# Layer-norm modulation as two VectorE passes, and another order of the first and last batch, in a fused linear-attention kernel

## The edit

- ScalarE's normalising pass of y and GpSimd's addition are gone. VectorE does (y - mean) * row0 (`centred`) as soon as the mean is there, and then value * rstd + row1 (`modulated`). GpSimd's chain for y has two small operations where it had five.
- First batch: x goes through statistics, root and normalisation in two pairs of tiles. The 16 small products of k's bias columns stand in two parts at other places of TensorE's order, and are done as their weight blocks arrive. On ScalarE, v's weights are split and scaled block by block in turn.
- The low parts of x of batch 2 are made by GpSimd and not VectorE; k's low parts of batch 1 come ahead of the low part of the output weights; the statistics of batch 3's x come later.
- In the last batches' ends the order on VectorE, TensorE, ScalarE and GpSimd differs: output products of batch 14 stand elsewhere, and the last tile's low part of h is made by VectorE.
- The transpose of a tile of h waits for that tile's output product of the batch before and no longer for all four.

The core of the diff:

```diff
+            def rstd_of_x0(pair):
+
+                lanes = slice(2 * pair, 2 * pair + 2)
+                pool.wait_ge(const_ready, 4)
+                pool.wait_ge(x0var_ready, 2 * pair + 2)
+                nc.gpsimd.tensor_tensor(x_rstd[:, lanes], x_var[:, lanes], half_power[:, lanes], ALU.pow).then_inc(xrstd_ready, 1)
+                pool.wait_ge(xrstd_ready, 2 * pair + 1)
+                nc.gpsimd.tensor_tensor(x_off[:, lanes], x_rstd[:, lanes], x_neg[:, lanes], ALU.mult).then_inc(xrstd_ready, 1)
...
             def rstd_of_y(lanes, count, chains):
                 pool.wait_ge(bv_ready, 1)
                 pool.wait_ge(ymv_ready, count)
                 nc.gpsimd.tensor_tensor(y_var[:, lanes], y_mv[:, lanes, 1], v_eps.to_broadcast([P, n]), ALU.add).then_inc(yvar_ready, 1)
-                nc.gpsimd.tensor_tensor(y_neg[:, lanes], y_mv[:, lanes, 0], minus_scale[:, lanes], ALU.mult).then_inc(yneg_ready, 1)
                 pool.wait_ge(yvar_ready, chains + 1)
-                nc.gpsimd.tensor_tensor(y_root[:, lanes], y_var[:, lanes], half_power[:, lanes], ALU.pow).then_inc(yroot_ready, 1)
-                pool.wait_ge(yroot_ready, chains + 1)
-                nc.gpsimd.tensor_tensor(y_rstd[:, lanes], y_root[:, lanes], x_scale[:, lanes], ALU.mult).then_inc(yrstd_ready, 1)
-                pool.wait_ge(yneg_ready, chains + 1)
-                nc.gpsimd.tensor_tensor(y_off[:, lanes], y_root[:, lanes], y_neg[:, lanes], ALU.mult).then_inc(yrstd_ready, 1)
-
...
-            def shifted(j, t):
-                pool.wait_ge(scaled_ready, NT * j + t + 1)
-                nc.gpsimd.tensor_tensor(yhat[:, t, :], yhat[:, t, :], mod_all[:, 1, :], ALU.add).then_inc(mod_ready, 1)
...
                 for t in range(NT):
                     q_low(0, t)
                 rstd_of_x(2)
+                pool.wait_ge(bias_loaded, 16 * 3)
+                residual(0)
+                for t in range(NT):
+                    x_low(2, t)
+                k_low(1, 0)
+                k_low(1, 1)
+                rstd_of_y(slice(0, NT), NT, 0)
+                k_low(1, 2)
+                k_low(1, 3)
                 weight_low("o", wo_raw, wo_hi, wo_lo, wolo_ready)
-                for f in range(NF):
-                    k_low(1, f)
             def body(i):
-                rstd_of_y(slice(0, NT), NT * i, i - 1)
-                for t in range(NT):
-                    shifted(i - 1, t)
+                if i > 1:
+                    rstd_of_y(slice(0, NT), NT * i, i - 1)
                 if i > 1:
                     for f in range(NF):
                         k_low(i, f)
                 for t in range(NT):
                     h_low(i - 1, t)
-                if i == 1:
-                    pool.wait_ge(bias_loaded, 16 * 3)
-                    residual(0)
-                elif i == B - 1:
-                    residual(i)
-                q_low(i, 0)
-                if i + 2 < B:
-                    rstd_of_x(i + 2)
-                for t in range(1, NT):
+                for t in range(NT):
+                    if i == B - 1 and t == 0:
+                        residual(i, (0, 1))
                     q_low(i, t)
...
             rstd_of_y(slice(0, 2), NT * (B - 1) + 2, B - 1)
+            h_low(B - 1, 0)
             rstd_of_y(slice(2, 4), NT * (B - 1) + 4, B)
-            for t in range(NT):
-                h_low(B - 1, t)
+            h_low(B - 1, 1)
+            h_low(B - 1, 2)
...
+            x_normalise(0, 0)
+            x_normalise(0, 1)
+            x0_high(0)
+            x0_high(1)
             cond_T = COND_BANK[:, 0:NE * B]
             act.wait_ge(cond_turned, 1)
             nc.scalar.activation(cond_tanh[:], cond_T, ACT.Tanh, scale=0.5).then_inc(condact_ready, 1)
             nc.scalar.activation(cond_half[:], cond_T, ACT.Copy, scale=0.5).then_inc(condact_ready, 1)
-            for t in range(NT):
-                x_normalise(0, t)
-            for t in range(NT):
-                x0_high(t)
+            x_normalise(0, 2)
+            x_normalise(0, 3)
+            x0_high(2)
+            x0_high(3)
...
-            def y_normalise(j, t):
-                if j == B - 1:
-                    act.wait_ge(yrstd_ready, 2 * j + 2 * (t // 2 + 1))
-                elif t == 0:
-                    act.wait_ge(yrstd_ready, 2 * j + 2)
-                nc.scalar.activation(yhat[:, t, :], yhat[:, t, :], ACT.Identity, scale=y_rstd[:, t:t + 1],
-                                     bias=y_off[:, t:t + 1]).then_inc(yhat_ready, 1)
...
-            for t in range(NT):
-                x_statistics(0, t)
-            x_moments(0)
+            def x0_pair(pair):
+                lanes = slice(2 * pair, 2 * pair + 2)
+                for t in (2 * pair, 2 * pair + 1):
+                    x_statistics(0, t)
+                dve.wait_ge(xstat_ready, 2 * pair + 2)
+                for t in (2 * pair, 2 * pair + 1):
+                    nc.vector.bn_aggr(x_mv[:, t, :], x_stats[:, t, :]).then_inc(xmv_ready, 1)
+                dve.wait_ge(xmv_ready, 2 * pair + 2)
+                nc.vector.tensor_scalar(x_var[:, lanes], x_mv[:, lanes, 1], EPS, X_SCALE ** -2, ALU.add, ALU.mult).then_inc(x0var_ready, 1)
+                nc.vector.tensor_scalar(x_neg[:, lanes], x_mv[:, lanes, 0], -1.0, None, ALU.mult).then_inc(x0var_ready, 1)
+
+            x0_pair(0)
             dve.wait_ge(rows_turned, 1)
             nc.vector.tensor_copy(par[:], SIDE_BANK[:, 0:NROW]).then_inc(par_ready, 1)
             nc.vector.tensor_copy(mask_col[:], SIDE_BANK[:, 64:64 + B * NT]).then_inc(maskcol_ready, 1)
             dve.wait_ge(maskcol_ready, 1)
             nc.vector.tensor_reduce(mask_top, mask_col[:], AX.X, ALU.max, apply_absolute_value=True).then_inc(maskcol_ready, 1)
+            x0_pair(1)
...
-            def scaled(j, t):
+            def centred(j, t):
+
                 if t == 0:
                     dve.wait_ge(mod_loaded, 16 * (j + 1))
-                dve.wait_ge(yhat_ready, NT * j + t + 1)
-                nc.vector.tensor_tensor(yhat[:, t, :], yhat[:, t, :], mod_all[:, 0, :], ALU.mult).then_inc(scaled_ready, 1)
+                dve.wait_ge(ymv_ready, NT * j + t + 1)
+                nc.vector.scalar_tensor_tensor(out=yhat[:, t, :], in0=yhat[:, t, :], scalar=y_mv[:, t, 0:1], in1=mod_all[:, 0, :],
+                                               op0=ALU.subtract, op1=ALU.mult).then_inc(centred_ready, 1)
+
+            def modulated(j, t):
+
+                dve.wait_ge(centred_ready, NT * j + t + 1)
+                dve.wait_ge(yrstd_ready, j + 1 if j < B - 1 else j + t // 2 + 1)
+                nc.vector.scalar_tensor_tensor(out=yhat[:, t, :], in0=yhat[:, t, :], scalar=y_rstd[:, t:t + 1], in1=mod_all[:, 1, :],
+                                               op0=ALU.mult, op1=ALU.add).then_inc(mod_ready, 1)
...
             def second_body():
+                centred(0, 0)
+                centred(0, 1)
                 v_out(1, 0)
-                for t in range(NT):
-                    x_low(2, t)
+                centred(0, 2)
+                centred(0, 3)
+                modulated(0, 0)
+                modulated(0, 1)
                 v_out(1, 1)
                 v_low(1, 0)
-                for t in range(NT):
-                    scaled(0, t)
+                modulated(0, 2)
+                modulated(0, 3)
                 v_out(1, 2)
                 v_low(1, 1)
                 v_out(1, 3)
                 v_low(1, 2)
                 silu(0, 0)
+                v_low(1, 3)
                 silu(0, 1)
                 q_out_max(1, 0)
                 silu(0, 2)
                 silu(0, 3)
-                v_low(1, 3)
                 q_out_max(1, 1)
                 q_out_max(1, 2)
                 q_total(1, 0)
                 q_total(1, 1)
                 k_inverse(1)
                 q_out_max(1, 3)
-                for t in range(NT):
-                    x_statistics(3, t)
-                x_moments(3)
                 tail(1)
             def body(i):
                 more = i + 1 < B
                 early, further = more and i > 1, i + 2 < B
+                centred(i - 1, 0)
+                centred(i - 1, 1)
                 k_out(i, 0)
+                centred(i - 1, 2)
+                centred(i - 1, 3)
                 if early:
                     x_low(i + 1, 0)
-                scaled(i - 1, 0)
                 k_out(i, 1)
+                k_biases(i, 0)
                 if early:
                     x_low(i + 1, 1)
-                k_biases(i, 0)
-                scaled(i - 1, 1)
-                scaled(i - 1, 2)
+                modulated(i - 1, 0)
+                modulated(i - 1, 1)
                 k_out(i, 2)
                 if early:
                     x_low(i + 1, 2)
-                scaled(i - 1, 3)
+                modulated(i - 1, 2)
                 k_out(i, 3)
                 k_biases(i, 1)
+                modulated(i - 1, 3)
                 if early:
                     x_low(i + 1, 3)
...
```

(205 more changed lines are left out.)

63 lines of the change are left out of this document (29 added, 34 removed).

## What the kernel has to compute

```python
xn = _ln(x, ln_w, ln_b)
q = xn @ Wq + bq
k = xn @ Wk + bk + (1.0 - src_mask) * -1000000.0
q = jax.nn.softmax(q.reshape(b, t, h, dh), axis=-1)
k = jax.nn.softmax(k.reshape(b, t, h, dh), axis=1)
v = ((xn @ Wv + bv) * src_mask).reshape(b, t, h, dh)
att = jnp.einsum('bnhd,bnhl->bhdl', k, v)
y = jnp.einsum('bnhd,bhdl->bnhl', q, att).reshape(b, t, d)
emb_out = (jax.nn.silu(emb) @ W_emb + b_emb)[:, None, :]
scale, shift = jnp.split(emb_out, 2, axis=2)
hh = _ln(y, ln2_w, ln2_b) * (1.0 + scale) + shift
hh = jax.nn.silu(hh) @ W_out + b_out
return x + hh
```

## The kernel as it stood

| Quantity | Before |
|---|---|
| Median of 3 executions | 832.83 us (830.2 to 835.94) |
| Profiled execution, its time | 831.27 us |
| Profiled execution, its span | 829.5 us |
| TensorE matmul busy | 784.2 us (95%) |
| VectorE busy | 716.8 us (86%) |
| ScalarE busy | 540.2 us (65%) |
| GpSimd busy | 479.8 us (58%) |
| TensorE's mean granted clock, share of full | 0.989 |
| Share of the chain that ended last: TensorE, VectorE | 69%, 18% |

### Profiler output for the unedited kernel

How to read it: one execution, slowest core, us unless ns; L and a number is a source line. 1 busy time by engine, 2 the same in 40 slices (tenths; PEclk the granted TensorE clock), 3 DMA queues, 4 the chain that set the end, 5 groups by cost and what they waited for, 6 DMA issues and landing times.

```text
span 829.5 us, 13718 instructions
## 1 busy us (share of the span) xinstructions
PE 784.2 (95%) x4761; PEld 402.2 (48%) x4761; DVE 716.8 (86%) x1332; ACT 540.2 (65%) x1232; POOL 479.8 (58%) x510
## 2 busy tenths in 40 slices
PE   4989888999999999999999999999999999999976
PEld 4445444454545545454454545445454545554442
DVE  5798999989899898988989898898889888987884
ACT  4478767576857667585757758675775868584651
POOL 1273766566555555755565565656656575556831
PEclk9999999999999999999999999999999999999998
DMA  9745668666777676656777866666877685483725
GB/s 321 267 85 120 168 115 178 124 161 148 114 166 154 168 142 172 128 139 149 142 163 147 171 128 153 144 130 166 152 167 128 154 149 123 112 163 77 128 52 152
DMA packets 292557, 122.71 MB, mean 148 GB/s; under 512 B 267820, under 2 KB 268536, under 8 KB 292488
## 3 DMA queue, kind: packets, MB, share of 16 engines
q1 hardware_dynamic: 292352, 121.74, 66.5%
q10 hardware_dynamic: 136, 0.10, 0.1%
HBM read 38.90 MB, written 16.84 MB: 67 GB/s over the span
## 4 chain that ended last, share of the span: by engine, by line
PE 69%; DVE 18%; ACT 5%; issue 3%; DMA 3%; POOL 2%; SPq 0%; POOLq 0%; DVEq 0%; ACTq 0%
PE bank L1165 67%; DVE yhat L896 2%; DVE v_lo L889 2%; ACT q L600 1%; DVE x_stats L715 1%; DVE y_stats L955 1%; DVE kT L871 1%; PE bank L1238 1%; DVE yhat L950 1%; DVE q_max L908 1%; DVE q L905 1%; DMA qT<-kq_split 1%; DVE h L900 1%; DVE q_bias L910 1%; DMA xin<-in_x 1%
## 5 line engine op out<-in xcount | busy, mean ns | idle before, releaser
L1165 PE MATMUL bank<-wo_hi,hT 128*128 128x512 f16 x512 | 157.4, 383 | 6.9 <-DMA hT<-xh_split 5.8
L1165 PE MATMUL bank<-wv_hi,xT 128*128 128x512 f16 x512 | 156.1, 381 | 2.5 <-DVE yhat L950 2.5
L1165 PE MATMUL bank<-wq_hi,xT 128*128 128x512 f16 x512 | 155.7, 379 | 1.7 <-POOL wq_lo L425 1.6
L600 ACT ACTIVATE q<-q,q_bias 128x64 f32<-128x64 f32 x512 | 128.7, 334 | 23.9 <-DVE q_bias L910 23.5
L1165 PE MATMUL bank<-xT,wk_hi 128*128 128x512 f16 x480 | 142.8, 379 | 0.0
L418 POOL TENSOR_TENSOR kq_split<-q,kq_split 128x512 f16<-128x512 f32 x64 | 74.3, 1161 | 106.6 <-ACT kq_split L602 106.5
L406 POOL TENSOR_TENSOR yhat<-yhat,mod_all 128x512 f32<-128x512 f32 x60 | 88.9, 1492 | 54.4 <-DVE yhat L896 54.4
L410 POOL TENSOR_TENSOR xh_split<-h,xh_split 128x512 f16<-128x512 f32 x64 | 80.0, 1260 | 55.2 <-ACT xh_split L575 55.2
L414 POOL TENSOR_TENSOR kq_split<-kT,kq_split 128x512 f16<-128x512 f32 x64 | 80.3, 1263 | 34.3 <-ACT kq_split L587 34.0
L556 ACT ACTIVATE yhat<-yhat,y_off,y_rstd 128x512 f32<-128x512 f32 x64 | 46.9, 803 | 80.8 <-POOL y_off L395 80.8
L1165 PE MATMUL bank<-wo_lo,hT 128*128 128x512 f16 x256 | 98.2, 384 | 0.0
(11 more groups left out here) (180 smaller groups left out, 1572.6 us busy)
## 6 DMA issues: line engine op xcount, KB each, us to landing
xin<-in_x SPq DMA_DIRECT2D x15, 1024.0 KB, 5.8
out<-xin SPq DMA_DIRECT2D x15, 1024.0 KB, 5.0
mod_all<-mod_rows_scratch SPq DMA_DIRECT2D x16, 512.0 KB, 4.2
mask_raw<-in_mask_BxSx_fk SPq DMA_DIRECT2D x16, 256.0 KB, 5.7
xin<-in_L_cond_W_emb SPq DMA_DIRECT2D x2, 1024.0 KB, 13.9
xin<-in_x SPq DMA_DIRECT2D x4, 256.0 KB, 4.4
h<-in_L_cond_Wk SPq DMA_DIRECT2D x4, 256.0 KB, 6.1
q<-in_L_cond_Wv SPq DMA_DIRECT2D x1, 1024.0 KB, 8.5
```

The lines of the kernel that those rows point to most:

```text
L600: nc.scalar.activation(head, head, ACT.Exp, bias=q_bias[:, t, e:e + 1]).then_inc(qexp_ready, 1)
L1165: last = nc.tensor.matmul(dst, left, right, start=(n == 0), stop=(n == len(pairs) - 1))
```

## Forecast, written ahead of the run

TensorE was taken to bound the steady batches, so gains come only where it idles: 4, 1.5, 2 and 2 us, 9.5 us less 0.5 us for the middle, take 832.8 to about 824 us, range 817 to 831 us.

## On the chip

Change in run time: -2.7%.

The kernel after takes 810.02 us (median of 4; 808.63 to 810.43) beside 832.71 us for the kernel before (830.2 to 835.94): a ratio of 0.9733, 95% interval 0.9702 to 0.9764. The profiled spans are 829.5 and 808.6 us, so 20.9 us are to be found.

The account below looks back on a forecast made before the run.

Parts of the forecast that it names:

- In the steady batches TensorE sets the pace ... the middle should keep its time: Steady batches: TensorE, busy 98.28 of 100 us, is the limit, so their time changes by at most 1 us over all.
- VectorE gets 3 to 4 us more in each batch: Each batch of about 48 us: a second VectorE pass of 0.7 to 0.95 us per tile adds 3 to 4 us.
- Some of it returned: Each batch: part of VectorE's added 3 to 4 us comes back as GpSimd is less busy beside it; no size given.
- The round trip through ScalarE and GpSimd: From 86 to 134 us: its removal, with x's low parts and statistics leaving VectorE's chain, gives 4 us.
- A start worth 5.5 us: Start: 1.5 us from two x chains and bias columns in TensorE's gaps, and 4 us from 86 to 134 us.
- The second body: From 86 to 134 us, TensorE busy 40.09 of 48 us: a shorter VectorE chain gives 4 us.
- An end worth 4 us: End: 2 us from a shorter chain from statistics to last h, 2 us from a smaller clock fall.
- The strongest way to a slower kernel: VectorE gives k, v or q late, 1 us in each of 14 batches, with half the end gains: 842 us.

## Afterwards

### Why the prediction was wrong

The prediction gave 824 us (817 to 831); the kernel took 810.02 us. The main cause of the measured outcome is a wait that the prediction took for TensorE's own pace: in ten of the thirteen batches of the middle the attention product stood 0.78 to 0.79 us for VectorE's last low part of v. The change shortened the time that VectorE takes from y's arrival to that tile from 33.75 to 31.57 us. The wait went, batches came every 46.80 us instead of 47.84, and 12.6 of the 20.9 us of span were gained there. The two VectorE passes alone, put into the kernel before, gained 15.7 us of span, 11.8 of them in the middle.

- **"In the steady batches TensorE sets the pace ... the middle should keep its time": this step failed.** TensorE was busy 98.28 of 100 us, and the forecast gave the missing 1.72 us no cause. They were waits of 0.78 and 0.79 us, marked "issue", one in each batch, and one of 0.15 us; the long ones ended about 0.10 us behind a tile of VectorE, here and in every other batch that had one. The time between batches fell from 47.84 to 46.80 us, 12.6 us in all where at most 1 us was allowed for. An engine at 98% of its time is bound by another one if that other one ends the last 2%, in every batch.
- **VectorE gets 3 to 4 us more in each batch: wrong, it got none.** One pass of 0.95 us became two of 0.74 us, 2.1 us more for four tiles. But in 100 us of the middle VectorE was busy 88.63 us before and 89.97 after, which is 42.4 us in a batch of 47.84 and 42.1 us in one of 46.80. The rest came back, in the main, from operations that GpSimd had held up. k_max and k_bias, two small operations on the way to k, fell from means of 403 and 619 ns (over 130 to 750 us) to 162 and 161 ns, and the low parts of x from 944 to 848 ns; these do depend on GpSimd's additions, for with the additions alone left out of the kernel before they took 157, 162 and 688 ns. h fell from 860 to 724 ns, but not through the additions: it kept 859 ns when they alone were left out, and 724 ns when four were put back into the kernel after. Which part of the change moved h is not shown by a run of its own. "Some of it returned" had the mechanism, without a size. (The forecast counted 64 additions on GpSimd; there were 60, as VectorE made the last batch's four.) With four additions that nobody reads put back on GpSimd in the kernel after, the two passes meant 939 ns each, the wait of 0.78 us returned, and the time was 826.91 us.
- **The round trip through ScalarE and GpSimd was counted at the start only.** VectorE idled 25.0 us for ScalarE's tile over the whole kernel, 1.6 us in a batch. With ScalarE's pass left out of the kernel before, that idle time went and the wait with it (818.54 us); with only GpSimd's addition left out the idle time stayed and the wait went as well (814.6 us). So VectorE was about 1 us late, and either of the two costs, 1.6 and 2.6 us of the 33.75, was larger than that. In the kernel after both are gone, and the second passes use up part of what they gave.
- **A start worth 5.5 us: mis-sized, 2.5 us up to batch 1's attention product.** Up to batch 0's attention product, where the two chains for x and the bias columns' places work, the two traces differ by 1.1 us (1.5 forecast). That is not clear of the scatter: four traces with the old start reach it after 68.33 to 72.13 us, two with the new one after 66.85 and 68.01 us. The second body gave 1.4 us up to batch 1's attention product and 0.9 us more up to batch 2's (52.26 us before, 51.41 us after), where 4 us were forecast. In that body TensorE was busy 43.37 of 48 us instead of 40.09, but its mean clock fell from 0.96 to 0.93, and a wait of 2.6 us for q's transpose was left, beside one of 3.4 us for y ahead of v.
- **An end worth 4 us: right in kind, 5.8 us measured** behind batch 14's attention product. With the two passes alone in the kernel before, 2.8 us came, and none of them from a shorter way behind the last statistics: from VectorE's last operation that takes y out of a bank to the end the kernel took 27.62 us before and 27.59 us with the passes alone. They left the last 48 matmuls in one run of 13.19 us, with a clock of 0.87 in the last 30 us. With the whole change this way takes 20.89 us, 6.7 us less, and the clock of the last 30 us is 0.94, while the way from batch 14's attention product to that operation is 1.0 us longer than before (64.68 and 63.72 us). The order of the last batch was not run by itself, so that it gives the other 3.0 us is read from these traces and not shown by a run of its own.
- **The strongest way to a slower kernel, VectorE late by 1 us more in every batch (842 us), did not come.** It named the right engine, with the wrong sign: VectorE was already late by that much in the kernel before.

VectorE's last operation that takes y out of a bank, before and after:

```profile
801.88 0.69 DVE L950 TENSOR_TENSOR yhat<-bank,q_inv 128x512 f32<-128x512 f32 x1 [1.11 <-PE bank L1165]
```

```profile
787.71 0.68 DVE L975 TENSOR_TENSOR yhat<-bank,q_inv 128x512 f32<-128x512 f32 x1
```

Windows of the kernel before, where its last run of matmuls begins (columns: us, busy PE, PEld, DVE, ACT, POOL, PEclk, DMA share, GB/s):

```profile
805.00:810.00 5.00, 2.02 (x10) 0.70 (x8) 3.57 (x6) 3.86 (x6) 3.06 (x5) 1.00 0.00 0
810.00:815.00 5.00, 2.16 (x6) 0.80 (x7) 4.93 (x8) 2.16 (x4) 0.51 (x1) 0.69 0.57 107
815.00:820.00 5.00, 5.00 (x16) 1.84 (x15) 1.38 (x2) 0.64 (x2) 2.26 (x2) 0.63 0.51 97
```

The same view of the kernel after, at its own last matmuls:

```profile
790.00:795.00 5.00, 4.37 (x22) 1.79 (x19) 4.34 (x6) 1.55 (x3) 2.25 (x3) 1.00 0.55 108
795.00:800.00 5.00, 3.10 (x14) 1.09 (x12) 4.18 (x6) 1.06 (x2) 1.16 (x1) 1.00 0.41 81
800.00:808.00 8.00, 5.35 (x24) 2.27 (x24) 1.50 (x2) 0.00 (x0) 0.00 (x0) 1.00 0.79 278
```

In the kernel before TensorE idled 5.82 us ahead of its last 48 matmuls and then ran the first of them in part at the lower of its two levels (1.2 GHz): the mean clock is 0.69 and 0.63 in the two windows. In the kernel after the products of the last tiles start one by one, with gaps of 0.24 to 1.67 us, and the higher level (2.4 GHz) is kept from 790 to 808 us.

### What to carry to other kernels

An engine that is busy 98% of a steady stretch can still be bound by another: look at what ends its small regular gaps, by the times of the instructions that the code waits for, also where the profile says "issue". Here a second pass on VectorE was free, as it took an addition off GpSimd and a round trip out of VectorE's fixed order. Count the idle time and the stretched operations of the engine that gets the work, not only the pass that is added. Where two costs are each larger than the lateness, removing either is enough, and only putting one back shows what it is still worth.

### What the runs showed of the hardware

- In these traces VectorE operations with two tensors in SBUF were held up beside GpSimd operations; those that read a PSUM bank kept their length. v_lo took 0.74 us alone and 1.56 us where GpSimd made low parts of h, h 0.68 and 1.37 us, xh_split 0.69 and 1.52 us; q<-bank had a mean of 738 ns in both kernels. The Trainium skill, "SBUF — State Buffer", section "SBUF: two separate sides", says that such a VectorE operation and a GpSimd operation take turns under an exclusive lock, the later one blocked for the whole of the other. The traces agree: in the kernel before a k_bias that began at 339.68 us ended at 340.75 us, with the end of the GpSimd operation beside it (339.59 to 340.74 us). What GpSimd loses is smaller in what was measured: the four additions put back took 1.38, 1.30, 1.30 and 1.58 us in one batch (5.56 us), and four of the same size in that batch, beside VectorE operations with at most one large tensor in SBUF, took 4.98 us together.

```profile
339.68 1.07 DVE L880 TENSOR_TENSOR k_bias<-bk_shift,k_max 128x2 f32<-128x2 f32 x1
```

```profile
339.59 1.15 POOL L414 TENSOR_TENSOR kq_split<-kT,kq_split 128x512 f16<-128x512 f32 x1
```

- The smallest operations lose most in proportion: of the two k_bias of a steady batch, 128x2 each, one took 0.16 us in the kernel before and the other 1.07 us, as it stood behind GpSimd's low part of k, which followed the last addition directly. With four additions back to back they took 0.16 us both: one fell into the gap of 0.15 us between two additions (428.38 us), the other came when GpSimd was done (434.39 us). What the contention costs depends on where the operations fall.
- The Trainium skill, "Perfetto Trace Analysis", section "Optimizing Scalar/DVE Operations", warns that moving work between GpSimd and VectorE might not help, as they share a read port. Here moving GpSimd's addition and ScalarE's pass to VectorE paid: VectorE's busy time went from 716.8 to 715.2 us with 60 instructions more.
